# The three stages of a feed-forward in one program per engine, with a streamed combine

### What is the reference?

```python
x = _layernorm(x, norm_g, norm_b)
se = _layernorm(slot_embeds, slot_g, slot_b) * scale
logits = einsum('bnd,esd->bnes', x, se)
dispatch = softmax(logits, axis=1)                                  # over the tokens
combine = softmax(logits.reshape(B, N, -1), axis=-1)                # over the 1024 slots
slots = einsum('bnd,bnes->besd', x, dispatch)
gate = gelu(einsum('besd,edf->besf', slots, Wg) + bg)
up = einsum('besd,edf->besf', slots, Wu) + bu
eout = einsum('besf,efo->beso', gate * up, Wd) + bd
return einsum('bns,bso->bno', combine, eout.reshape(B, E * S, -1))
...
x = x + 0.5 * ffn(layernorm(x)); x = x + attention(layernorm(x)); x = x + 0.5 * ffn(layernorm(x))
```

### What does the change do?

Each of the three stage functions now returns one program per engine, and `feed_forward` runs them one after the other inside one block: no barrier and no clearing of semaphores between the stages. SBUF buffers stand at fixed addresses (`AT_...`), the 8 PSUM banks are shared. Functions of a later stage are called inside the earlier one: the weights of experts 0 and 1 are loaded and those of expert 0 split while the route still drains, its last tile finishes the first 8 experts' slots ahead of the other 8; the first logits of combine are loaded and shifted during the experts.

In combine the buffers of the parts (`e_hi`, `e_lo`) are single instead of double. The first chunks go chunk by chunk over all four tiles, the last three tile by tile; a part is written again when the matmuls of the group before have read it (`chunk_used` for chunks 0 to 3, `mixed` for 4 to 7). VectorE takes the remainder of four chunks instead of five, and their exponentials lie in PSUM. The row maxima of all groups are split, transposed once, stored in HBM, read back as rows, and spread by one matmul over two partitions in the fp32r type; the diagonals are gone. Unchanged lines are indented differently; that is left out here.

```diff
 def feed_forward(nc, c, tag, prm, x_in, x_out, scratch):
     with ExitStack() as ctx:
-        route_stage(...); expert_stage(...); combine_stage(...)
+        al = Scope(nc, ctx, tag)
+        banks = [al.ps(f"bank{i}", [P, BANK]) for i in range(8)]
...
+        block = ctx.enter_context(nc.Block())
+        @block.sync
+        def _(sp):
+            r_programs[0](sp)
+            e_programs[0](sp)
+            c_programs[0](sp)
...
# route, sync: first group of the drain without fill
+                if drain and not fill and g == 0:
...
+                    experts.load_first(sp)
# route, gpsimd
+                if drain and not fill and g == NG - 2:
+                    experts.first_up_lo(pool)
...
+                if drain and not fill and g == NG - 1:
+                    pool.wait_ge(e_tr, 1 + HB * GT * (B * NG - 1))
+                    experts.first_down(pool)
# route, vector
+                if drain and not fill and g == 1:
+                    dve.wait_ge(row_tr, 1 + B * NG)
+                    dve.wait_ge(logit_mm, NSC * B * NG)
+                    experts.first_gate_up(dve)
...
+                if drain and not fill and g == NG - 2:
+                    inverse_sums(b, j + 1)
# route, scalar: after the shift of the last batch's slots of half h
+            if h == 0:
+                experts.first_in_hi(act)
# route, tensor: last tile of the last group
+            if stop and not fill:
+                for h in range(HB):
...
+                    mm.then_inc(first_half if h == 0 else dispatched, 1)
+                return
# experts: new
+    def load_first(sp):
+        for q in range(2):
+            load_weights(sp, q, q)
+    def first_gate_up(dve):
+        dve.wait_ge(gate_up_loaded[0], 2 * DMA)
+        for n in "gu":
+            dve.tensor_scalar(hi[n][0][:, :, :], raw[n][0][:, :, :], 1.0, None, ALU.mult).then_inc(first_hi, 1)
+        dve.wait_ge(first_hi, 1)
+        dve.tensor_tensor(lo["g"][0][:, :, :], raw["g"][0][:, :, :], rd(hi["g"][0][:, :, :]), ALU.subtract).then_inc(gate_lo, 1)
+    def first_up_lo(pool):
+        pool.wait_ge(first_hi, 2)
+        pool.tensor_tensor(lo["u"][0][:, :, :], raw["u"][0][:, :, :], rd(hi["u"][0][:, :, :]), ALU.subtract).then_inc(up_lo, 1)
+    def first_in_hi(act):
+        act.wait_ge(route["slots_done"], KD * HB * (B - 1))
+        act.wait_ge(route["last_slots_done"], KD)
+        slots_hi(act, 0, 0)
# experts, sync
+        combine.load_first(sp)
# experts, vector, before the last expert's output; tensor, before the last down projection
+        combine.first_shifts(dve)
+        combine.first_spread(pe)
# combine
-    BY_POOL = (1, 4, 6)
+    BY_POOL = (0, 2, 4, 6)
-        e_hi = [al.sb(f"e_hi{i}", [P, NSC, GN], F32R) for i in range(2)]
-        e_lo = [al.sb(f"e_lo{i}", [P, NSC, GN], F32R) for i in range(2)]
+    e_hi = al.sb("e_hi", [P, NSC, GN], AT_EXP, F32R)
+    e_lo = al.sb("e_lo", [P, NSC, GN], AT_EXP + 24576, F32R)
+    ps_y, ps_e, ps_r = banks[0:4], (banks[7], banks[4]), (banks[6], banks[5])
# combine, vector
-                dve.tensor_tensor(e_lo[par][:, sc, :], lt[par][:, sc, :], rd(e_hi[par][:, sc, :]),
+            dve.tensor_tensor(e_lo[:, sc, :], ps_e[BY_DVE.index(sc) % 2][:, :], rd(e_hi[:, sc, :]),
                                   ALU.subtract).then_inc(lo_by_dve, 1)
# combine, scalar
         def exponential(n, par, sc, first):
             act.wait_ge(shifted, NSC * n + sc + 1)
+            if sc in BY_DVE:
...
+                act.activation(ps_e[k % 2][:, :], lt[par][:, sc, :], ACT.Exp).then_inc(exp_done, 1)
+            else:
                 act.activation(lt[par][:, sc, :], lt[par][:, sc, :], ACT.Exp).then_inc(exp_done, 1)
         def hi_part(n, par, sc, first):
-                if sc == 0 and not first:
-                    act.wait_ge(mixed, GT * (n - 1))
             act.wait_ge(exp_done, NSC * n + sc + 1)
+            if not first:
+                if sc < TAIL:
+                    act.wait_ge(chunk_used, TAIL * (n - 1) + sc + 1)
+                else:
+                    act.wait_ge(mixed, GT * n)
# combine, tensor
-                pe.matmul(ps_r[par][:, :], c["ones"][:, :], diag[:, :, :].rearrange("p t q -> p (t q)"),
-                          start=True, stop=True).then_inc(max_mm, 1)
+        pe.matmul(ps_r[par][:, :], ones[0:2, :], max_rows[par][0:2, :], start=True, stop=True).then_inc(max_mm, 1)
...
+                for sc in range(TAIL + 1):
+                    pe.wait_ge(hi_done, NSC * i + sc + 1)
...
+                    for t, k in BEGIN.get(sc, [(t, sc) for t in range(GT)]):
...
+                        by_hi(i, bpar, t, k)
+                    if sc >= 1:
+                        lo_ready(i, sc - 1)
+                        for t in range(GT):
+                            mm = by_lo(i, bpar, t, sc - 1)
+                        mm.then_inc(chunk_used, 1)
...
+                for t in range(GT):
+                    for sc in range(TAIL + 1, NSC):
...
+                        by_hi(i, bpar, t, sc)
+                    for sc in range(TAIL, NSC):
...
+                        mm = by_lo(i, bpar, t, sc)
+                    mm.then_inc(mixed, 1)
```

More of the change, by code:

```diff
@@ L10 @@
+import math
+from collections import namedtuple
 from contextlib import ExitStack
@@ L59, in release, with __init__, sb, row @@
             self.nc.all_engine_barrier()
+class Stage:
+    def __init__(self, al, tag):
+        self.al, self.tag, self.named = al, tag, {}
+    def sb(self, name, shape, offset, dt=F32):
+        return self.al.nc.alloc_sbuf_tensor_at(self.al.tag + self.tag + name, shape, dt, offset=offset)
+    def row(self, offset, *tensors):
+        made = []
+        for name, shape, dt in tensors:
+            made.append(self.sb(name, shape, offset, dt))
+            offset += -(-4 * math.prod(shape[1:]) // 32) * 32
+        return made
+    def sem(self, name):
+        self.named[name] = self.al.sem(self.tag + name)
+        return self.named[name]
+    def __getitem__(self, name):
+        return self.named[name]
 def rd(ap):
@@ L940, in combine_stage @@
-def combine_stage(nc, c, tag, x_in, x_out, logits_dram, neg_row_max, eout):
+                            transposed_hi(i + 1, (g + 1) % 2, k)
+                if drain and g == 0:
+                    act.wait_ge(tsum_done, b)
+                    act.wait_ge(e_tr, 1 + HB * GT * (b - 1) * NG)
+                    if not fill:
+                        act.wait_ge(lt_stored[0], DMA * B)
+                    act.wait_ge(max_done, 2 * b - 1)
+                    exponentials(0, fill, range(HALF))
+                    act.wait_ge(max_done, 2 * b)
+                    exponentials(0, fill, range(HALF, HALF + 1))
+                    evict(0)
+                    tokens_hi()
+                    exponentials(0, fill, range(HALF + 1, HALF + 2))
+                    evict(1)
+                    exponentials(0, fill, range(HALF + 2, NSC))
+                    evict(2)
+                elif drain and fill:
+                    act.wait_ge(e_tr, 1 + HB * GT * j)
+                    exponentials(g, True, range(HALF - 1))
+                    logits_out(b, g - 1, i - 1, NSC - 1, drain)
+                    exponentials(g, True, range(HALF - 1, NSC))
+                    evict(0)
+                    tokens_hi()
+                    evict(1, 2)
+                elif fill:
+                    evict(0)
+                    if g > 0:
+                        evict(1)
+                    tokens_hi()
+                    if g == 0:
+                        evict(1)
+                    evict(*range(2, NSC))
@@ new lines, in emit @@
+                if drain:
+                    for t in range(GT):
+                        act.wait_ge(dispatched, 1 + GT * j + t)
+                        for h in range(HB):
+                            act.wait_ge(e_tr, 1 + HB * (GT * j + t) + h + 1)
+                            act.activation(e_hi[t % 2][:, h * BANK:(h + 1) * BANK], ps_t[h][:, :],
+                                           ACT.Copy).then_inc(e_hi_done, 1)
+                        evict(*((3, 4), (5,), (6,), (7,) if g == NG - 1 else ())[t])
+                        if not fill:
+                            for group, chunks in LATER[g][t]:
+                                if chunks[0] == 0:
+                                    act.wait_ge(lt_stored[group], DMA * B)
+                                exponentials(group, False, chunks)
@@ L946, in combine_stage @@
+def combine_stage(nc, c, al, banks, experts, x_in, x_out, logits_dram, max_rows_dram, eout):
     NT = T // P
@@ new lines, in combine_stage @@
+    TAIL = 4
+    AHEAD = 8
+    LO_AHEAD = 4
+    BEGIN = {0: [(t, 0) for t in range(GT - 1)],
+             1: [(t, 1) for t in range(GT - 1)] + [(GT - 1, 0), (GT - 1, 1)]}
+    FIRST = 4
+    first_place = AT_PARTS + 31744
+    lt = [al.sb("lt0", [P, NSC, GN], first_place), al.sb("lt1", [P, NSC, GN], AT_LOGITS + 3 * LOGITS_GROUP)]
+    e_hi = al.sb("e_hi", [P, NSC, GN], AT_EXP, F32R)
```

(292 more changed lines are left out.)

1465 lines of the change are left out of this document (630 added, 835 removed).

### What did one profiled run look like?

How to read it: one execution, slowest core, us unless ns; L and a number is a source line. 1 busy time by engine, 2 the same in 40 slices (tenths; PEclk the granted TensorE clock), 3 DMA queues, 4 the chain that set the end, 5 groups by cost and what they waited for, 6 DMA issues and landing times. The chain is left out here.

```text
span 2046.9 us, 35096 instructions
## 1 busy us (share of the span) xinstructions
PE 1850.0 (90%) x11750; PEld 1642.3 (80%) x11750; DVE 1418.9 (69%) x2447; ACT 1108.6 (54%) x2146; POOL 909.8 (44%) x1027
## 2 busy tenths in 40 slices
PE   1899999989699899969999968999999969989999
PEld 1778787878699699958999956878888759969998
DVE  5866667653788899944555467666665448889997
ACT  1456555564555677724444335565555635547775
POOL 1454545333566355512222135445462337645553
PEclk9999999999799799988999989999999989989999
DMA  2543333331554477731211135343332235546774
GB/s 69 200 165 145 132 115 144 114 113 30 185 179 169 155 258 261 254 109 42 80 63 61 52 134 216 134 155 124 112 133 103 83 108 196 171 165 216 256 256 165
DMA packets 106252, 297.97 MB, mean 146 GB/s; under 512 B 16160, under 2 KB 55968, under 8 KB 93856
## 3 DMA queue, kind: packets, MB, share of 16 engines
q1 hardware_dynamic: 106144, 296.62, 41.2%
HBM read 187.50 MB, written 109.08 MB: 145 GB/s over the span
## 5 line engine op out<-in xcount | busy, mean ns | idle before, releaser
L76 POOL TENSOR_TENSOR pool_carrier<-minus_half 128x1 f32<-128x1 f32 x236 | 75.1, 318 | 571.0 <-PE f1r_ps_s L667 136.3
L537 ACT ACTIVATE f1r_lt<-f1r_ps_l,slot_shift 128x512 f32<-128x512 f32 x128 | 88.2, 689 | 170.8 <-PE f1r_ps_l L634 170.8
L537 ACT ACTIVATE f2r_lt<-f2r_ps_l,slot_shift 128x512 f32<-128x512 f32 x128 | 88.2, 689 | 170.3 <-PE f2r_ps_l L634 170.3
L1186 PE MATMUL f2c_ps_y<-f2c_eo,f2c_e_hi 128*128 128x258 f32 (+1 forms) x512 | 151.0, 300 | 2.6 <-ACT f2c_e_hi L1142 2.4
L1186 PE MATMUL f1c_ps_y<-f1c_eo,f1c_e_hi 128*128 128x258 f32 (+1 forms) x512 | 151.1, 300 | 2.3 <-ACT f1c_e_hi L1142 2.2
L440 DVE TENSOR_TENSOR f1r_e_lo<-f1r_ps_t,f1r_e_hi 128x512 fp32r<-128x512 f32 x128 | 82.4, 684 | 93.5 <-ACT f1r_e_hi L600 93.1
L440 DVE TENSOR_TENSOR f2r_e_lo<-f2r_ps_t,f2r_e_hi 128x512 fp32r<-128x512 f32 x128 | 82.6, 684 | 92.3 <-ACT f2r_e_hi L600 91.8
L1187 PE MATMUL f1c_ps_y<-f1c_eo,f1c_e_hi 128*128 128x256 f32 (+1 forms) x512 | 143.8, 286 | 0.0
L1187 PE MATMUL f2c_ps_y<-f2c_eo,f2c_e_hi 128*128 128x256 f32 (+1 forms) x512 | 143.7, 286 | 0.0
L1197 PE MATMUL f1c_ps_y<-f1c_eo,f1c_e_lo 128*128 128x258 f32 (+1 forms) x512 | 135.8, 285 | 0.0
L1197 PE MATMUL f2c_ps_y<-f2c_eo,f2c_e_lo 128*128 128x258 f32 (+1 forms) x512 | 135.7, 285 | 0.0
(11 more groups left out here) (285 smaller groups left out, 6904.4 us busy)
## 6 DMA issues: line engine op xcount, KB each, us to landing
logits<-f1r_lt SPq DMA_DIRECT2D x16, 2048.0 KB, 7.3
f1c_lt<-logits SPq DMA_DIRECT2D x32, 1024.0 KB, 7.4
logits<-f2r_lt SPq DMA_DIRECT2D x16, 2048.0 KB, 7.3
f2c_lt<-logits SPq DMA_DIRECT2D x32, 1024.0 KB, 7.1
f1r_xin<-in_L_attn_x SPq DMA_DIRECT2D x16, 512.0 KB, 4.8
normalized<-f1r_xin SPq DMA_DIRECT2D x16, 512.0 KB, 2.7
f1r_xback<-normalized SPq DMA_DIRECT2D x16, 512.0 KB, 8.0
f1e_raw_g<-in_L_ffn_Wg SPq DMA_DIRECT2D x16, 512.0 KB, 4.1
```

The lines of the kernel that those rows point to most:

```text
L76: pool.tensor_tensor(c["pool_carrier"][:, col:col + 1], c["minus_half"][:, 0:1], c["minus_half"][:, 0:1], ALU.add)
L537: act.activation(lt[:, g, sc, :], ps_l[sc % 2][:, :], ACT.Identity, bias=c["slot_shift"][:, sc:sc + 1]).then_inc(logit_out, 1)
L1186: pe.matmul(ps_y[t][:, 0:LO], e_hi[par][:, sc, tile], eo[:, bpar, sc, 0:LO], start=sc == 0, stop=False)
```

### How long did it take before?

| | |
|---|---|
| time, median of 3 runs | 2055.74 us (2051.79 to 2056.63) |
| profiled execution | 2048.91 us, its span 2046.9 us |
| mean granted TensorE clock | 0.964 |
| busy: PE, DVE, ACT, POOL | 1850.0, 1418.9, 1108.6, 909.8 us |

### Faster or slower?

Faster: a run takes 3.1% less time than it did.

The kernel takes 1992.88 us (median of 4, 1985.45 to 1994.48) against 2055.54 us; the ratio is 0.9691, 95% interval [0.9664, 0.9718]. That is 62.7 us less, where 86 were predicted.

A forecast was written before the change was run, and what follows sets the result against it. TensorE was taken to bound most stages. Savings of 30 us at the experts' starts, 34 at combine's starts and 22 in steady groups sum to 86 us, from 2056 to 1970 us, range 1945 to 2005 us.

The forecast's parts named there:

- The start of the experts: At the experts' start in f1 and f2, preparing expert 0 during the drain saves 15 us a time, 30 in all.
- The start of combine: At combine's start in f1 and f2, loading and shifting first logits during the experts saves 17 us a time, 34 in all.
- The steady part: In combine's steady groups, one short matmul replaces TensorE's diagonal spread, saving 0.7 us a group, 22 us over 32 groups.
- VectorE's relief: In steady combine, VectorE, full at 117.5 of 120 us, loses a 1.09 us remainder a group, so TensorE decides alone.
- The rival, a stall on the single parts buffers: In combine, the last four chunks wait for the previous group, costing 114 us, ending near 2106 us; chance of slower 0.05.

### Why the prediction came out right, and its gain 23 us too large

The main cause is that TensorE no longer stands still at the stage starts. With the barriers put back and nothing prepared ahead, but the streamed combine kept, the kernel took 2036.5 us, so 43.6 of the 62.7 us gained came back. Of the other 19 us the trace has 16 in combine itself, which from its first product to its end took about 198 us then against 205.8 before. Another 2.6 us are in the waits at the experts, where the last tile of route stays in two halves.

Of the 23 us by which the gain fell short, 12 are missing in the steady groups of combine and 10 to 11 at its start; the experts gave 2 more than was forecast, and some 3 went to other places.

- **The start of the experts: right.** It was predicted that the waits of 19.1 and 18.5 us would shrink to about 4 us and give 30 us. They shrank to 2.6 us and gave 32.4. With only the weights loaded late they were 6.8 us and the kernel 8.5 us slower. So most of the old wait was not the weights' alone. In the trace of before, VectorE waits 6.7 us for the inverse sums (the reciprocals of the softmax sums, by which the slots are scaled) to come back from HBM, ScalarE shifts all slots, and only behind the barrier do the weights load and split. The change takes the sums a group earlier, halves the last tile's output, and drops the barrier as well. VectorE's wait in the trace of before:

```profile
DVE f1slots L515 <- DMA f1r_inv_rows<-inverse: 6.7, 1, 6.7
```

- **The start of combine: the right mechanism, sized too large.** 17 us a time were predicted, about 12 came: 7 in the pause before the first product and 4.8 in the first groups. The term counted 20 us lost between 675 and 705 us in f1, but that window begins inside the last expert's matmuls, with a wait of 1.2 us. From the last expert matmul to the end of combine, 16 steady groups taken off, 17.6 us were lost. And 3 us were left for the start after the change, where 5.4 us are lost in f1 and 6.2 in f2: the wait alone is 3.4 us, and behind it the granted clock stands at half for a while, so that the 8 us from the first product on have a mean clock of 0.79. With the starts undone some 9 of the 12 us went; about 3 stayed with the streamed combine.
- **The steady part: the step that failed.** It was predicted that the short spread would save 0.7 us a group, 22 us in all. A group went from 12.4 to 12.1 us, about 10 us in 32 groups. The products start 0.120 us apart before and after. The old spread put in 0.86 us, less than the 1.0 us a group that its busy time of 10.4 us in ten groups suggested, and the new one still puts in 0.62. With the spread left out the kernel took 1976.2 us, 0.60 us less for each. Two rows instead of 128 do not make it short: it keeps its 512 columns, and products of 512 columns in route start 0.23 us apart where those of 256 in combine start 0.12 apart. The other 0.4 us are wider distances to the products before and behind it, whose cause was not tried.
- **VectorE's relief was no gain in the steady groups.** It was predicted that VectorE, as full as TensorE, would cease to matter. It did fall from 156 to 130 busy us in 160, as it takes one remainder fewer a group and the others read PSUM (0.69 us) instead of SBUF (1.09 us). But 96 products of 0.120 us and a spread of 0.86 us already made up the 12.4 us of most groups before; the relief alone was not tried. "SBUF — State Buffer" of the Trainium skill ("Who interferes with whom") says that a VectorE operation with two SBUF inputs contends with a GpSimd operation that reads SBUF. The trace agrees: with two SBUF inputs this remainder took 679 to 1690 ns in f1, with one in PSUM 680 to 693 ns. Of the 80 with two SBUF inputs, the 33 that ran while no GpSimd operation did took 679 to 695 ns, and all over 1100 ns lay beside one for 0.5 us or more.
- **The rival, a stall on the single parts buffers, did not reach TensorE.** It would have cost 3.6 us a group. The wait is there, on ScalarE: in the steady window of the changed kernel its high parts wait 36.3 us for products, about 2.8 us a group. TensorE does not wait for them: without the spread it ran 1332 products in 160 us with no idle time, so chunks 4 to 7 were ready in time. ScalarE's wait (us in total, times, longest):

```profile
ACT f1c_e_hi L1304 <- PE f1bank L1338: 36.3, 12, 3.9
```

- **What was not in the sum:** the streamed combine gains about 3 us in the first groups of each combine: from the first product to the end, combine took about 198 us with its start undone and 205.8 before, of which the steady groups explain 4.8. The order chunk by chunk, in which every chunk that arrives feeds four tiles and not one, is a likely reason, but it was not tried alone. The trace shows the clock with it: granted at half for 14.7 us from the first product of f1 on before, for 4.1 us with the streamed combine and its start undone. Half of the 10.6 us between them, 5 us, is an estimate of what that is worth, enough for the 3 us.

What stays open is how the old wait at the experts divides between the earlier inverse sums, the halved last tile and the slots' shift; they were not tried one by one.

### What carries over to other kernels?

Where the engine that sets the pace is full inside the stages, look at its first wait in every stage: here 19 us were slot sums, barrier, load and splitting, and all but 2.6 us of it could run under the stage before. Before relief of a second engine that looks as full is counted as gain, subtract the pacing engine's own work per group from the group's time; here nothing was left. Size what an inserted instruction costs by the distance of its neighbours in the timeline, before and after, not by its rows or its busy time.

### What did the runs show of the hardware?

A matmul of 2 rows and 512 columns in fp32r has a duration of 0.50 us and pushed the products of a stream 0.62 us apart; the 128-row matmuls of 512 columns in route last 0.39 to 0.41 us and start 0.23 us apart. "TensorE: Matmul & The Clock Gate" of the Trainium skill ("Why this matters for your kernels") says that a matmul of 32 rows takes the time of one of 128; the trace, with 2 rows, agrees that few rows save nothing.

A short pause of TensorE can be followed by a slow stretch. After the wait of 2.6 us at the experts of f1 the first ten matmuls ran at full clock, and then the granted clock fell to half, the lower of its two levels, for about 3.3 us; at the experts of f2 it fell 0.9 us after the same wait (windows of the kernel after, f1: length; PE, PEld, DVE, ACT, POOL busy; clock, DMA share, GB/s):

```profile
509.90:512.50 2.60, 0.03 (x1) 0.03 (x1) 2.27 (x5) 2.51 (x5) 0.00 (x0) 1.00 0.00 0
512.50:513.70 1.20, 1.20 (x10) 1.20 (x11) 0.00 (x0) 1.17 (x2) 0.00 (x0) 1.00 0.87 87
513.70:517.00 3.30, 3.30 (x18) 3.30 (x18) 2.85 (x2) 3.27 (x6) 2.10 (x1) 0.51 0.99 354
517.00:525.00 8.00, 8.00 (x68) 8.00 (x68) 6.44 (x10) 5.55 (x10) 5.22 (x5) 0.99 0.43 143
```

Matmuls of 256 columns start 0.21 us apart in that stretch and 0.12 us apart outside of it, so some 15 of them lose 1.4 us. Before, after 19 us of waiting, the first 20 ran at half clock too, from the first on: a wait seven times shorter did not save the slow stretch, and the experts of f1 take 150.1 us in both. Not every pause of about this length has one: after two of 2.1 to 2.2 us in the route of f1 the clock stayed at full in this trace, and fell to half in that of the kernel with the barriers put back.
